# Attention output kept transposed and moved by DMA, softmax sums inverted together, q and k rows held for three heads

## The edit

The output of a job stays transposed: it is copied from PSUM to a pair of SBUF buffers, and SyncE moves the output rows and the rows of the sums (the columns of ones give 16 equal ones) by 8 DMAs into `oT` and into `sums`, which is the storage of `xT`. Sums are inverted for whole parts: the lower 128 of 256 features during job 19, the upper in the last job and in `project_heads`. `project_heads` has no transposes. q and k rows are held for three heads. The bias of the values, the gate and the bias of the projection are applied by GpSimd in the attention stage. `TURNS` has no O and another order.

```diff
-TURNS = {13: "ASSVASSAVSSAVASSAVSSAVASSVASVSSAVASSVASSVASSOVSMASSAVSSAV",
-         16: "SSAVSASSVSAVSSAVSSAVSSAVSSAVSSAVSSASVASVSSASVSAVSSOVSSMASAVSVASSVA"}
+TURNS = {13: "ASSVASVASSSAVASSVASSAVSSAVASSVASSVASSAVSSAVMSSVASASVSSAV",
+         16: "SSAVASSSAVSASVASSVASSVASSVASSVASSVASSVASSVASSVASSVSVSSMAVSSAVSSAV"}
...
+        def out_rows(sp, j):
+            h, half = j // 2, j % 2
+            of, to = slice(h % 8 * DH, (h % 8 + 1) * DH), slice(half * QROWS, (half + 1) * QROWS)
+            sp.wait_ge(s.acc_out, j + 1)
+            for dst, at in ((oT, 0), (sums, DH)):
+                for i in range(4):
+                    sp.dma_start(dst[of, h // 8, half * QROWS + i * 2 * P:half * QROWS + (i + 1) * 2 * P],
+                                 b.o_t[32 * i + at:32 * i + at + DH, j % 2, :]).then_inc(o_in[j % 2], 16)
...
             for j in range(JOBS):
                 max_rows(sp, j)
-                if j % 2 == 0 and j and j // 2 + 1 < NH:
-                    h = j // 2 + 1
+                if j >= 2:
+                    out_rows(sp, j - 2)
+                if j % 2 == 0 and j // 2 + 2 < NH:
+                    h = j // 2 + 2
...
-                    sp.wait_ge(s.scores, 2 * NT * 2 * (h - 1))
+                    if h >= HB:
+                        sp.wait_ge(s.scores, 2 * NT * 2 * (h - HB + 1))
...
+            for j in range(JOBS - 2, JOBS):
+                out_rows(sp, j)
             sp.wait_ge(s.m_in, 32 * JOBS)
...
         # GpSimd, values(h), every head
-                nc.gpsimd.tensor_copy(b.v[:, h % 2, :, 0:DH], v_all[:, h, 0:NT, :]).then_inc(s.v_in, 1)
+                nc.gpsimd.tensor_tensor(o, v_all[:, h, 0:NT, :], vbias[...].broadcast_to([P, NT, DH]), ALU.add).then_inc(s.v_in, 1)
+            # after head 10's values: oT[:, 0] times sums[:, 0] in four parts of 512
...
         # TensorE, ring_group
-                    for c in range(2):
-                        mm = nc.tensor.transpose(b.ring[...], b.o_t[:, c * P:(c + 1) * P], g.ident[:, :])
...
-            def normalise(j, bank):
+            def invert(q):
+                if q == 0:
+                    for i in range(2):
+                        dve.wait_ge(o_in[i], OUT * NH // 2)
+                nc.vector.reciprocal(sums[:, 0, q * BANK:(q + 1) * BANK], sums[:, 0, q * BANK:(q + 1) * BANK]).then_inc(s.inverse, 1)
...
+                if gr.kind == "chunk" and gr.job == 19 and gr.at % 4 == 0 and 8 <= gr.at < 24:
+                    invert(gr.at // 4 - 2)
...
+            dve.wait_ge(o_in[0], OUT * NH)
+            nc.vector.reciprocal(sums[:, 1, 0:QROWS], sums[:, 1, 0:QROWS]).then_inc(s.inverse, 1)
+            dve.wait_ge(s.inverse, 5)
+            nc.vector.tensor_tensor(oT[:, 1, 0:QROWS], oT[:, 1, 0:QROWS], sums[:, 1, 0:QROWS], ALU.mult).then_inc(s.scaled, 1)
...
         # project_heads, VectorE
+            def scale(q):
+                of = slice(q * BANK, (q + 1) * BANK)
+                nc.vector.reciprocal(sums[:, 1, of], sums[:, 1, of]).then_inc(s.inverse, 1)
+                dve.wait_ge(s.inverse, q - 1)
+                nc.vector.tensor_tensor(oT[:, 1, of], oT[:, 1, of], sums[:, 1, of], ALU.mult).then_inc(s.scaled, 1)
+
             for t in range(TT + 2):
+                if t == 3:
+                    dve.wait_ge(o_in[1], OUT * NH)
+                    scale(2)
+                if t == 5:
+                    scale(3)
```

More of the change, by code:

```diff
@@ L404, in plan @@
                     group("max", j + 1, 0, 1)
-            elif turn == "O":
-                if j:
-                    group("out", j - 1, 0, 1)
             elif count["chunk"] < total:
@@ L410, in plan, with attention @@
     order += [("weigh", *divmod(i, NT)) for i in range(weighed, JOBS * NT)]
-    group("out", JOBS - 1, 0, 1)
     return groups, order
-def attention(nc, g, name, n, out, kvT, xT, ranges, w, bias, brow, group, part, v_all, keep=None, mask_row=None, also=()):
+def attention(nc, g, name, n, oT, sums, o_in, kvT, xT, ranges, w, bias, brow, group, part, v_all, vbias, v_loaded, p_in, pbias, gate=None, keep=None, mask_row=None):
     sides = [(kvT, n), (xT, TOK)]
@@ L440, in attention @@
     pieces = pieces[:FIRST] + [pieces[at] for at in mixed]
-    PB = 4
+    PB, HB = 4, 3
     groups, order = plan(NT, JOBS, CHUNKS, [(at, 2 if pieces[at][0] == "block" else 1) for at in range(FIRST, len(pieces))])
     last_chunk = {gr.job: gr.order for gr in groups if gr.kind == "chunk"}
-    order_of = {(gr.kind, gr.job): gr.order for gr in groups if gr.kind in ("max", "out")}
-    incs_of = {(gr.kind, gr.job): gr.incs for gr in groups if gr.kind in ("max", "out")}
+    max_at = {gr.job: gr.order for gr in groups if gr.kind == "max"}
     with stage(nc, name, ["wabs", "xmax", "xstep", "bounds", "step", "spread", "ready", "evac", "hi_early", "lo_early", "hi", "lo", "v_set",
-                          "q_rows", "k_rows", "mask_in", "k_in0", "k_in1", "q_in0", "q_in1", "q_in2", "q_in3", "m_in", "consts", "v_in",
-                          "scores", "probs", "pv", "acc_out", "ring_in", "ring_out", "neg_max", "split", "rsum"],
-               [("q", [P, 2, QROWS], F16), ("k", [P, 2, NT * P], F16), ("v", [P, 2, NT, 2 * DH], F32),
+                          "q_rows", "k_rows", "mask_in", "k_in0", "k_in1", "k_in2", "q_in0", "q_in1", "q_in2", "q_in3", "q_in4", "q_in5", "m_in", "consts", "v_in",
+                          "scores", "probs", "pv", "acc_out", "ring_in", "ring_out", "neg_max", "split", "inverse", "scaled", "gated", "biased"],
+               [("q", [P, HB, QROWS], F16), ("k", [P, HB, NT * P], F16), ("v", [P, 2, NT, 2 * DH], F32),
                 ("p", [P, PB, 2, BANK], F32), ("mx", [P, 2, CHUNKS], F32), ("nm", [P, 2, CH], F32),
-                ("mparts", [P, 2, 2, CH], F16), ("mt", [4 * CH, 2, P], F16), ("o_t", [P, BANK // 2], F32), ("rs", [P, 2, CH * 2], F32),
+                ("mparts", [P, 2, 2, CH], F16), ("mt", [4 * CH, 2, P], F16), ("o_t", [P, 2, 2 * P], F32),
                 ("xmax", [P, 2, KC], F32), ("xabs", [P, 2, KC], F32), ("rows", [1, 2, D], F32), ("v8", [1, 8], F32),
@@ L456, in attention @@
                [("s", [P, 3, BANK], F32), ("ring", [P, 4, BANK], F32), ("acc", [P, BANK], F32)]) as (s, b, block):
-        q_in = [[s.q_in0, s.q_in1], [s.q_in2, s.q_in3]]
-        k_in = [s.k_in0, s.k_in1]
-        LOAD = 6 * 16
+        q_in = [[s.q_in0, s.q_in1], [s.q_in2, s.q_in3], [s.q_in4, s.q_in5]]
+        k_in = [s.k_in0, s.k_in1, s.k_in2]
+        LOAD, OUT = 6 * 16, 8 * 16
+        VSTEPS = 1 if keep is None else 2
         wabs = b.p[:, 0, :, :].rearrange("p a b -> p (a b)").rearrange("p (j k d) -> p j k d", j=2, k=KC)
@@ L477, in load_keys @@
             of = slice(h % 8 * DH, (h % 8 + 1) * DH)
-            eng.dma_start(b.k[o:o + DH, h % 2, 0:n], part[of, h // 8, 0, 0, 0:n]).then_inc(k_in[h % 2], 16)
-            eng.dma_start(b.k[o + DH:o + 2 * DH, h % 2, 0:n], part[of, h // 8, 0, 0, 0:n]).then_inc(k_in[h % 2], 16)
-            eng.dma_start(b.k[o + LOWROWS:o + MROWS, h % 2, 0:n], part[of, h // 8, 0, 1, 0:n]).then_inc(k_in[h % 2], 16)
+            eng.dma_start(b.k[o:o + DH, h % HB, 0:n], part[of, h // 8, 0, 0, 0:n]).then_inc(k_in[h % HB], 16)
+            eng.dma_start(b.k[o + DH:o + 2 * DH, h % HB, 0:n], part[of, h // 8, 0, 0, 0:n]).then_inc(k_in[h % HB], 16)
+            eng.dma_start(b.k[o + LOWROWS:o + MROWS, h % HB, 0:n], part[of, h // 8, 0, 1, 0:n]).then_inc(k_in[h % HB], 16)
         def load_queries(eng, h, half, o):
@@ L485, in load_queries @@
             c0 = half * QROWS + (BANK if o else 0)
-            eng.dma_start(b.q[o:o + DH, h % 2, to], part[of, h // 8, 1, 0, c0:c0 + BANK]).then_inc(q_in[h % 2][half], 16)
-            eng.dma_start(b.q[o + DH:o + 2 * DH, h % 2, to], part[of, h // 8, 1, 1, c0:c0 + BANK]).then_inc(q_in[h % 2][half], 16)
-            eng.dma_start(b.q[o + LOWROWS:o + MROWS, h % 2, to], part[of, h // 8, 1, 0, c0:c0 + BANK]).then_inc(q_in[h % 2][half], 16)
+            eng.dma_start(b.q[o:o + DH, h % HB, to], part[of, h // 8, 1, 0, c0:c0 + BANK]).then_inc(q_in[h % HB][half], 16)
+            eng.dma_start(b.q[o + DH:o + 2 * DH, h % HB, to], part[of, h // 8, 1, 1, c0:c0 + BANK]).then_inc(q_in[h % HB][half], 16)
+            eng.dma_start(b.q[o + LOWROWS:o + MROWS, h % HB, to], part[of, h // 8, 1, 0, c0:c0 + BANK]).then_inc(q_in[h % HB][half], 16)
         def load_first(eng, o):
@@ L498, in load_first @@
             load_queries(eng, 0, 0, o)
+        def out_rows(sp, j):
[6 more added lines that the diff above has]
+                                 b.o_t[32 * i + at:32 * i + at + DH, j % 2, :]).then_inc(o_in[j % 2], 16)
         def max_rows(sp, j):
-            sp.wait_ge(s.ring_out, order_of["max", j] + 1)
+            sp.wait_ge(s.ring_out, max_at[j] + 1)
             if j:
@@ L506, in max_rows @@
             for u, o in enumerate((0, TILE2)):
-                sp.dma_start(b.q[o + MROWS:o + ROWS, h % 2, half * BANK:(half + 1) * BANK].rearrange("i (t c) -> i t c", t=CH),
```

(136 more changed lines are left out.)

## The computation

```python
def attn(xq, xkv):                      # 2048 query rows, D = 256, 16 heads of 16
    q, k, v = xq @ Wq + bq, xkv @ Wk + bk, xkv @ Wv + bv
    s = einsum('bqhd,bkhd->bhqk', q, k) / sqrt(16)
    return einsum('bhqk,bkhd->bqhd', softmax(s), v).reshape(B, L, D)
x = x + attn(adaLN(x), adaLN(ctx)) @ Wp + bp        # L0: 1601 context rows
x = x + gated_experts(x, prototype_attention(x))    # L1: not touched by the change
x = x + gate_a * (attn(mod(ln(x))) @ Wp + bp)       # L2s: self, 2048 rows
x = x + attn(ln(x), ln(ctx)) @ Wp + bp              # L2c: 1601 rows
x = x + gate_m * mlp(mod(ln(x)))
# L3s, L3c and an MLP as in L2; L3c masks keys: where(mask, -inf, s)
```

## The kernel as it stood

| | before |
|---|---|
| median of 3 runs | 4405.34 us (4404.16 to 4405.45) |
| profiled execution, its own time | 4401.15 us |
| its span | 4399.4 us |
| TensorE (PE) busy | 4086.2 us, 93% |
| VectorE (DVE) busy | 3215.2 us, 73% |
| ScalarE (ACT) busy | 3078.3 us, 70% |
| GpSimd (POOL) busy | 156.8 us, 4% |
| granted TensorE clock, mean | 0.972 of full |

### One profiled run, no edit

How to read it: one execution, slowest core, us unless ns; L and a number is a source line. 1 busy time by engine, 2 the same in 40 slices (tenths; PEclk the granted TensorE clock), 3 DMA queues, 4 the chain that set the end, 5 groups by cost and what they waited for, 6 DMA issues and landing times. The chain is left out here.

```text
span 4399.4 us, 84468 instructions
## 1 busy us (share of the span) xinstructions
PE 4086.2 (93%) x32618; PEld 1613.3 (37%) x32618; DVE 3215.2 (73%) x4710; ACT 3078.3 (70%) x5269; POOL 156.8 (4%) x230
## 2 busy tenths in 40 slices
PE   6899998999997999998899998989999988999989
PEld 3232326545563222224333334632222233322246
DVE  5899974432036999996699996169999966998860
ACT  2899992221114999996599996149999965999961
POOL 1000000000002000000100000020000011000000
PEclk9899998999999999999999999989999999999999
DMA  2000001001001000000000001010000000000000
GB/s 64 11 18 17 16 11 39 2 9 48 0 0 22 18 16 15 18 18 9 18 16 15 18 18 36 1 22 18 16 14 18 18 9 19 16 16 16 18 23 20
DMA packets 87673, 78.62 MB, mean 18 GB/s; under 512 B 42514, under 2 KB 75747, under 8 KB 87272
## 3 DMA queue, kind: packets, MB, share of 16 engines
q1 hardware_dynamic: 86312, 72.11, 7.0%
q10 hardware_dynamic: 960, 1.10, 0.2%
HBM read 27.29 MB, written 2.10 MB: 7 GB/s over the span
## 5 line engine op out<-in xcount | busy, mean ns | idle before, releaser
L727 ACT ACTIVATE L2sat_p<-L2sat_s,L2sat_alpha 128x512 f32<-128x512 f32 x1024 | 613.1, 691 | 19.7 <-PE L2sat_s L641 19.5
L727 ACT ACTIVATE L3sat_p<-L3sat_s,L3sat_alpha 128x512 f32<-128x512 f32 x1024 | 613.1, 691 | 19.7 <-PE L3sat_s L641 19.5
L829 DVE TENSOR_REDUCE L3sat_mx<-L3sat_ring 128x2 f32<-128x1024 f32 x512 | 591.9, 1218 | 33.8 <-PE L3sat_ring L621 29.2
L829 DVE TENSOR_REDUCE L2sat_mx<-L2sat_ring 128x2 f32<-128x1024 f32 x512 | 591.8, 1218 | 33.7 <-PE L2sat_ring L621 29.1
L727 ACT ACTIVATE L3cat_p<-L3cat_s,L3cat_alpha 128x512 f32<-128x512 f32 (+1 forms) x832 | 507.4, 690 | 39.4 <-PE L3cat_s L641 35.9
L727 ACT ACTIVATE L0at_p<-L0at_s,L0at_alpha 128x512 f32<-128x512 f32 (+1 forms) x832 | 507.6, 690 | 38.5 <-PE L0at_s L641 35.1
L829 DVE TENSOR_REDUCE L3cat_mx<-L3cat_ring 128x2 f32<-128x802 f32 x512 | 481.2, 987 | 66.1 <-PE L3cat_ring L621 54.6
L727 ACT ACTIVATE L2cat_p<-L2cat_s,L2cat_alpha 128x512 f32<-128x512 f32 (+1 forms) x832 | 507.0, 690 | 32.1 <-PE L2cat_s L641 28.5
L829 DVE TENSOR_REDUCE L0at_mx<-L0at_ring 128x2 f32<-128x802 f32 x512 | 481.3, 987 | 65.1 <-PE L0at_ring L621 53.7
L829 DVE TENSOR_REDUCE L2cat_mx<-L2cat_ring 128x2 f32<-128x802 f32 x512 | 481.5, 987 | 58.5 <-PE L2cat_ring L621 46.6
L652 PE MATMUL L3sat_acc<-L3sat_p,L3sat_v 128*32 128x256 f32 x4096 | 328.0, 392 | 2.0 <-ACT L3sat_p L727 1.8
(11 more groups left out here) (509 smaller groups left out, 4921.8 us busy)
## 6 DMA issues: line engine op xcount, KB each, us to landing
L2sat_k<-L2s_part SPq DMA_DIRECT2D x93, 64.0 KB, 2.3
L3sat_k<-L3s_part SPq DMA_DIRECT2D x93, 64.0 KB, 2.3
L0at_k<-L_part SPq DMA_DIRECT2D x93, 50.0 KB, 2.2
L2cat_k<-L2c_part SPq DMA_DIRECT2D x93, 50.0 KB, 2.2
L3cat_k<-L3c_part SPq DMA_DIRECT2D x93, 50.0 KB, 2.2
L_w<-in_L_xcond_e_w SPq DMA_DIRECT2D x3, 1536.0 KB, 11.7
L0at_q<-L_part SPq DMA_DIRECT2D x189, 16.0 KB, 1.8
L2sat_q<-L2s_part SPq DMA_DIRECT2D x189, 16.0 KB, 1.8
```

What stands on the lines that cost most here:

```text
L727: nc.scalar.activation(b.p[0:rows, tile_at % PB, u, :], b.s[0:rows, unit % 3, :], ACT.Exp, scale=b.alpha[0:rows, 2:3]).then_inc(s.probs, 1)
L829: nc.vector.tensor_reduce(b.mx[:, gr.job % 2, gr.at:gr.at + gr.count], b.ring[:, gr.bank:gr.bank + gr.count, 0:WIDE], AX.X, ALU.max).then_ ...
```

## Timing with the edit

The kernel now needs 3.8% more time.

| | before | after |
|---|---|---|
| median | 4405.3 us (4404.16 to 4405.45, 4 runs) | 4570.8 us (4565.02 to 4573.84, 4 runs) |
| ratio after/before | | 1.0375, 95% interval 1.0357 to 1.0393 |
| profiled execution, and its span | 4401.15, 4399.4 us | 4565.02, 4563.2 us |
| granted TensorE clock, mean | 0.972 | 0.925 |

What follows compares the result with a forecast made beforehand. TensorE, busy 93% of the span, was taken to bound all five attentions. From 4405 us, gains of 152 us and losses of 75 us gave 4328 us; the forecast was 4325 us, between 4275 and 4375.

Steps and rivals of the forecast that it cites:

- The way to a slower kernel: SyncE's 16 further issues per head delay the maxima's rows; 160 jobs wait a microsecond or more; about 4440 us; slower 0.04.
- TensorE as the bound, and waits ahead of it as gain: All five attentions: TensorE busy 93% of the span, so work or waits removed from its stream are gained in full.
- the term of 43 us: Three attentions over 1601 keys: loads issued a head earlier end TensorE's waits for query rows, gaining about 43 us.
- The transposes: Job outputs: removing their transposes gains 14.0 us and 0.6 us of waiting per attention, 73 us over five.
- the wait for the copy of the accumulator: Product with the values, three attentions over 1601 keys: new order hides the 12.0 us wait in each, gaining 36 us.
- The reciprocals: Job 19: four close together, an estimated 3.2 us for 512 columns, cost TensorE 9 us per attention, 45 us.
- The ends of the attentions: Tails: 8 DMA issues of 0.6 us follow the last copy; 5 us more for each tail, 25 us.
- GpSimd's added work: Start of the attentions: a longer GpSimd start costs 5 us in all.

## Looking back

### Why the prediction was wrong

The main cause of the measured outcome: in every second job the change gives SyncE's queue more to issue than the job is long. In an even job the queue issues 2 DMAs with the rows of the maxima, 8 that move the output and 18 that load q and k rows, 28 in all at 0.63 us, 17.7 us; in the attentions over 1601 keys a job lasts 15.6 us when nothing waits. The rows of the next maxima, which the scores need, stand behind all that and go out late. TensorE idles about 3 us in nearly every second job (35, 36 and 33 us in the three attentions) and runs at the lower clock for some 7 us soon after it (granted clock of these attentions 0.87 to 0.88, before 0.97 to 0.99). With the same DMAs issued 19 in each job, and nothing else altered, the kernel took 4338.8 us against 4570.8: this one ordering costs 232 us, all of it in these three attentions, and turns a gain of 66 us into a loss of 165 us. In the attentions over 2048 keys, where the rows of the maxima go out every 19 to 20 us, the queue just fits, and they became 7.5 us faster each.

Point by point:

- The kernel was forecast faster, at 4325 us, and came out slower, at 4571 us. The step that failed is that SyncE's work was never summed against the length of a job. The issue of 0.6 us was in hand and was used only for the end of an attention, 5 us. Times the 28 issues of an even job it gives 16.8 us, and 17.7 us with the 0.63 us from one issue to the next in the same trace. A job of the kernel before took 17.6 us (563.2 us / 32), and by the prediction's own gains and losses for that attention an estimated 16.5 us after the change. That sum would have shown that the batch fits barely or not at all.
- The way to a slower kernel was named: issues of SyncE that delay the rows of the maxima. It was priced as a microsecond or more in each of 160 jobs, stated as 4440 us (a microsecond in each on top of the sum would be 4488 us), with a chance of 0.04. The path was the right one and its form was not: 38 jobs (12 or 13 in each of three attentions) waited 2.7 us each, 104 us in all. The other 128 us of the 232 were in no term. The lower clock can account for them: against the kernel with the loads spread, the mean granted clock of the three attentions is 0.08 to 0.10 lower over some 600 us each, an estimated 160 us of TensorE's time. What part the engines' restart after each wait has was not separated.
- TensorE as the bound, and waits ahead of it as gain: borne out. With q and k rows held for three heads as the only change, the kernel took 4351.1 us, 54 us less, for the term of 43 us. The wait for q rows went from 16.9 to 1.2 us in the L0 attention.
- The transposes (73 us) and the wait for the copy of the accumulator (36 us, from the new order of turns): both are gone from the rows of after. The changed kernel with the old order took 39 us more, but not where the term put it: the three attentions over 1601 keys, with up to 7.8 us of that wait back in each, took as long together as with the new order, in both cases held up by the late rows of the maxima, and the two over 2048 keys, which had no such term, took 20 and 22 us more. So the 36 us were not confirmed by a run.
- The reciprocals: 512 columns took 3.33 us and were well sized (3.2 us, from rows of 8 and 16 columns); what they cost TensorE was mis-sized, 14 us for each attention by the matmuls missing in the windows, not 9 us. Its idle time there, 8.2 us, is about what was forecast; the clock, down to 0.64, is the rest.
- The ends of the attentions took 29 us more in all, for 25 us forecast. Their start, from the first normalisation to the first score, took 14 us more in all five (L2s alone 76.6 us for 69.3), where 5 us was forecast for GpSimd's added work. The kernel with three heads held and none of that work, except the memsets of the third place, took 15.6 us more at the same place, so by these traces the third place brings this, and not the biases and the gate.
- All terms together, without the full queue: the sum was 4328 us, and the kernel with its loads spread took 4339 us. Its attentions were 110 us shorter than before, for 107 us forecast. In part that is luck: the q rows brought more than their term, the reciprocals cost more, and some of the order's gain lay in attentions that had none forecast. Beyond what the three heads brought, the rest of the change was forecast at a gain of 34 us and measured at 12 us. What was missing for the outcome was the time of SyncE's queue.

### What to carry to other kernels

Before adding DMAs, count the issues of the queue that has to carry them, in the busiest period of the loop, times the time from one issue to the next, and set this against the length of the period as it will be after the change. Where one short DMA on that queue is urgent, spread the long batches evenly so that it never stands behind a whole batch. Here 19 issues in each period of 15.6 us cost no wait to speak of (0.2 us in an attention), 24 in every second one 4.0 us, and 28 in every second one 35 us. The engines' busy shares don't show such a limit: the queue has no row among them, and the DMA engines stood at a mean share of about 0.1. The Trainium skill ("Perfetto Trace Analysis", What "DMA-bound" means) lists the issuing engine's sequencer, filled without a gap, as a way to be DMA-bound of its own; the timeline of SyncE here agrees for a part of the time, with no gap between its issues from 266.67 to 285.67 us. Over two jobs it is not full: it stands still for 11 us soon after, and so the order of the issues was enough to mend it.

### What the runs showed of the hardware

A wait of 2.9 us of TensorE was followed by some 7 us at a granted clock of 0.50, and an attention with 13 such waits had a mean clock of 0.88, for 0.97 with the same DMAs in another order; the 232 us that they cost are over twice the 104 us of waiting. While four reciprocals of 3.3 us held VectorE, and TensorE was idle 8.2 us of 30 in pieces, the clock fell on a smaller scale (0.83, 0.64 and 0.68 in three windows of 10 us). One DMA issue on SyncE's queue took 0.59 us, one each 0.63 us, for loads and moves of 16, 50 and 64 KB alike; a few took 1 to 1.7 us. The time of a reciprocal is close to linear in its columns: 0.20 us for 8, 3.33 us for 512, 6.55 us for 1024.
